# VectorE's norms and edge steps moved behind the second unit of a shot, masks split between VectorE and GpSimd, scatter dealt evenly over the tiles

**Profiler page.** The page is one execution under the profiler, slowest core; times in us unless marked ns, Lnnn a source line. Parts: engine busy times, 40 slices in busy tenths (PEclk is TensorE's granted clock), DMA queues, the critical chain, the costliest instruction groups (busy, mean ns, idle before and its releaser), DMA issues. The chain is left out here.

```text
span 4853.8 us, 106163 instructions
## 1 busy us (share of the span) xinstructions
PE 4657.3 (96%) x41612; PEld 3253.9 (67%) x41612; DVE 3661.4 (75%) x6947; ACT 2853.7 (59%) x5313; POOL 1985.1 (41%) x2463
## 2 busy tenths in 40 slices
PE   7999999999999999989999889999999998989999
PEld 5666766667777677766666656666666666656666
DVE  7988888986666666679998777877787757846555
ACT  6888988889999899878888811111111113122111
POOL 1111111117777777731010067777777771200000
PEclk9999999999999999999999989999999999999999
DMA  3211221111121112111111042121221220132553
GB/s 100 65 56 61 63 60 53 52 48 55 54 55 55 46 52 57 53 53 48 55 46 48 29 108 60 56 56 56 56 59 54 56 50 29 36 117 104 204 199 148
DMA packets 220176, 329.26 MB, mean 68 GB/s; under 512 B 84256, under 2 KB 149024, under 8 KB 216480
## 3 DMA queue, kind: packets, MB, share of 16 engines
q1 hardware_dynamic: 168000, 295.04, 18.5%
q0 software_dynamic: 49152, 26.63, 3.4%
q10 hardware_dynamic: 2528, 0.79, 0.1%
HBM read 201.80 MB, written 103.74 MB: 63 GB/s over the span
## 5 line engine op out<-in xcount | busy, mean ns | idle before, releaser
L491 DVE CUSTOM_DVE_ANT_0 sc<-ps,mb 128x1024 f32<-128x1024 f32 x1024 | 1245.9, 1221 | 485.6 <-PE ps L765 282.6
L402 ACT ACTIVATE pT<-ps 128x512 f32<-128x512 f32 x2048 | 1112.3, 598 | 237.0 <-PE ps L774 233.5
L971 ACT ACTIVATE x_hid<-x_ps,x_b 128x512 f32<-128x512 f32 x512 | 350.9, 687 | 1477.8 <-PE x_ps L962 1477.7
L394 ACT ACTIVATE sc<-sc,top 128x1024 f32<-128x1024 f32 x1024 | 1182.9, 1155 | 48.3 <-DVE top L491 44.2
L774 PEld LDWEIGHTS ps<-ident,sc 128*128 128x128 f32 x8192 | 896.1, 141 | 454.1 <-issue 436.3
L774 PE MATMUL ps<-ident,sc 128*128 128x128 f32 x8192 | 1108.2, 278 | 0.5 <-ACT pT L402 0.5
L1124 POOL DMA_INDIRECT m_G<-tab_scratch,m_arena x768 | 905.7, 1179 | 263.1 <-issue 226.0
L962 PE MATMUL x_ps<-x_xT,x_w 128*128 128x512 f32 x2048 | 925.4, 599 | 18.7 <-PEq L1486 10.5
L980 PE MATMUL x_ps<-x_w,x_hid 128*128 128x256 f32 x4096 | 937.2, 381 | 0.0
L980 PEld LDWEIGHTS x_ps<-x_w,x_hid 128*128 128x128 f32 x4096 | 765.9, 190 | 151.0 <-issue 59.6
L315 POOL DMA_INDIRECT cells_scratch<-skey,sidx x624 | 618.9, 992 | 216.0 <-issue 216.0
(11 more groups left out here) (235 smaller groups left out, 4522.8 us busy)
## 6 DMA issues: line engine op xcount, KB each, us to landing
adjb<-in_adj SPq DMA_DIRECT2D x128, 512.0 KB
early_scratch<-x_y SPq DMA_DIRECT2D x92, 512.0 KB
l_early<-early_scratch SPq DMA_DIRECT2D x23, 2048.0 KB, 8.4
xb<-in_x SPq DMA_DIRECT2D x128, 128.0 KB, 3.9
qd<-qf SPq DMA_DIRECT2D x128, 128.0 KB
x_scratch<-xb SPq DMA_DIRECT2D x128, 128.0 KB
xnT_scratch<-xn2T SPq DMA_DIRECT2D x32, 512.0 KB, 4.6
x_xT<-xnT_scratch SPq DMA_DIRECT2D x32, 512.0 KB, 5.3
```

Source lines behind the costliest of these rows:

```text
L394: act.activation(sc[:, u % SCR, :], sc[:, u % SCR, :], ACT.Exp, bias=top[:, u % 16:u % 16 + 1], scale=-1.0, accum_out=den[:, u % 16:u % 16 ...
L402: act.activation(pT[:, u % PTR, half * 512:half * 512 + 512], ps[:, T0 + half, :], ACT.Copy).then_inc(s_pc, 1)
L491: dve.tensor_tensor_reduce(out=sc[:, u % SCR, :], in0=ps[:, at:at + 2, :].rearrange("p b n -> p (b n)"), in1=mb[:, T % 4, :], scale=1.0, s ...
L971: act.activation(self.hid[:, n % 2, f, :], self.ps[:, f % 2, :], ACT.Gelu, bias=self.b1[:, n % NE, f:f + 1]).then_inc(self.s_act, 1)
```

**Old kernel.**

| what | value |
|---|---|
| median of 3 runs | 4857.08 us (4853.83 to 4857.93) |
| profiled execution | 4855.54 us, span 4853.8 us |
| PE, DVE, ACT, POOL busy in 200 to 1100 us (segments and part of rows) | 869.3, 796.4, 804.2, 114.0 of 900 us |
| the same in 1100 to 2100 us (mostly scatter) | 991.1, 654.8, 907.2, 765.4 of 1000 us |
| the same in 2100 to 2760 us (buckets, slots, end of attention) | 614.6, 578.5, 575.1, 65.6 of 660 us |
| granted TensorE clock in 2100 to 2120 us | 0.73 |
| the mask on VectorE (L473), one | 689 ns |

**Reference program.**

```python
x = x + gnn(layernorm(x), adj, ...)     # x: 16 x 1024 x 256, adj: 16 x 1024 x 1024 int32
x = x + ffn(layernorm(x), ..., edge_index)

def gnn(x, adj, ...):                   # dense attention under the mask, 8 heads of 32
    Q, K, V = proj(Wq, bq), proj(Wk, bk), proj(Wv, bv)
    scores = einsum('bhnd,bhmd->bhnm', Q, K) * 32 ** -0.5
    scores = where(adj[:, None] == 0, -inf, scores)
    out = einsum('bhnm,bhmd->bhnd', softmax(scores), V)
    return out.transpose(0, 2, 1, 3).reshape(b, n, 256) @ Wo.T + bo

def ffn(x, W_gat, att_src, att_dst, ..., edge_index):   # 1048576 edges
    h = (x_flat @ W_gat).reshape(M, 4, 4)
    a_src, a_dst = (h * att_src).sum(-1), (h * att_dst).sum(-1)
    ...                                 # softmax over the edges of a node, scatter-add of messages
    scores = layernorm(agg, gamma, beta).reshape(M, 4, 4).mean(1)
    # top 2 of 4 experts, softmax weights g; each expert: gelu(x @ W1 + b1) @ W2 + b2
    return sum(g[..., None] * expert(x))
```

**Modification.**

- VectorE: the second norm goes from unit 2 of a tile to unit 3, the first norm from unit 4 to unit 5, the mask from unit 6 to unit 7. These are the second units of a shot.
- The edge steps, one unit's share in every unit before, are dealt over the eight units as 1, 1, 0, 2, 1, 0, 1, 2.
- The masks of tiles outside the scatter are made by GpSimd; in the scatter (the "cells" graphs) VectorE makes them. Each engine has a semaphore of its own.
- The four operations for the attention coefficients of a graph, done in one place before, are done one in a unit, in four units; the store of the table goes one tile later.
- The buckets begin two tiles after the end of the scatter, not one.
- The scatter's 624 indirect DMAs are dealt 13 to a tile, where one or two whole groups of 8 fell to a tile.

The renaming of one semaphore's declaration is left out here.

```diff
@@ -177,6 +178,15 @@
         def bank_of_projection(n):
             return T0 + n % 2 if n < KQ_LEAD else B7
 
+        def masked_by_pool(j):
+
+            return j >= 2 and EDGE_WORK[(j - 2) // TN] != "cells"
+
+        def masked(j):
+
+            mine = masked_by_pool(j)
+            return s_mask[mine], sum(masked_by_pool(n) == mine for n in range(j + 1))
+
         def of_kq(n):
 
             return n // 8, ("k0", "q0", "k1", "q1")[n % 8 // 2], n % 2
@@ -196,7 +206,7 @@
             def load_adj(j):
                 b, t = j // TN, j % TN
                 if j >= 2:
-                    sp.wait_ge(s_mask, j - 1)
+                    sp.wait_ge(*masked(j - 2))
                 sp.dma_start(adjb[:, j % 2, :], d.adj[b, t * P:(t + 1) * P, :]).then_inc(s_adj[j % 2], 16)
 
             def duplicate(n):
@@ -246,7 +256,7 @@
 
             load_segment(0)
             load_segment(1)
-            for T in range(TILES + 6):
+            for T in range(TILES + 7):
                 at = T - EDGE_WORK.index("buckets") * TN
                 if at == 0:
                     load_cells(0)
@@ -269,7 +279,7 @@
                     half = j // 4
                     sp.wait_ge(s_xn2T, j + 1)
                     sp.dma_start(d.xnT[half // 2, :, :, half % 2 * 512:half % 2 * 512 + 512], xn2T[:, half % 2, :, :]).then_inc(s_xnTo[half % 2], 16)
-                j = T - 5
+                j = T - 6
                 if 0 <= j < TILES and j % TN == TN - 1:
                     b = j // TN
                     sp.wait_ge(s_tabs, b + 1)
@@ -301,7 +311,13 @@
                 pool.wait_ge(s_xn, j + 1)
                 pool.tensor_tensor(xb[:, j % (2 * TN), :], xb[:, j % (2 * TN), :], bo[:, :], ALU.add).then_inc(s_xbo, 1)
 
-            def scatter(k):
+            def make_mask(j):
+                pool.wait_ge(s_adj[j % 2], times(j, 2))
+                if j >= 4:
+                    pool.wait_ge(s_mx, H * (j - 3))
+                pool.tensor_scalar(mb[:, j % 4, :], adjb[:, j % 2, :], 0, -MASKED, ALU.is_equal, ALU.mult).then_inc(s_mask[1], 1)
+
+            def stage_keys(k):
                 b = k % 2
                 if k >= 2:
                     pool.wait_ge(s_scat[b], 16 * WORD * (k // 2))
@@ -311,9 +327,13 @@
                 pool.tensor_copy(skey[:, b, :], row[:, k * WORD:(k + 1) * WORD]).then_inc(s_stage, 1)
                 pool.wait_ge(s_stage, before + 2)
                 pool.tensor_tensor(dummy[:, 1:2], dummy[:, 0:1], dummy[:, 0:1], ALU.add).then_inc(s_stage, 1)
-                for c in range(WORD):
-                    pool.indirect_dma_start(d.cells, bass.IndirectOffsetOnAxis(ap=sidx[:, b, c:c + 1], axis=0), skey[:, b, c:c + 1], None,
-                                            bounds_check=P * CELLS - 1, oob_is_err=False).then_inc(s_scat[b], 16)
+
+            def scatter(m):
+                b, c = m // WORD % 2, m % WORD
+                if c == 0:
+                    stage_keys(m // WORD)
+                pool.indirect_dma_start(d.cells, bass.IndirectOffsetOnAxis(ap=sidx[:, b, c:c + 1], axis=0), skey[:, b, c:c + 1], None,
+                                        bounds_check=P * CELLS - 1, oob_is_err=False).then_inc(s_scat[b], 16)
 
             setup(1, pool.memset(ident[:, :], 0.0))
             setup(2, pool.affine_select(out=ident[:, :], in_=ident[:, :], compare_op=ALU.not_equal, fill=1.0, base=0,
@@ -345,12 +365,14 @@
                     invert_deviation(0, T + LN_LEAD + 1)
                 if T + LN_LEAD < TILES:
                     add_bo(T + LN_LEAD)
+                if T + 2 < TILES and masked_by_pool(T + 2):
+                    make_mask(T + 2)
                 if first <= T < first + slots_of:
                     if T == first:
                         pool.wait_ge(s_placed, 1)
                         pool.wait_ge(s_empty, 16 * NBSEG)
-                    for k in range(GROUPS * (T - first) // slots_of, GROUPS * (T - first + 1) // slots_of):
-                        scatter(k)
+                    for m in range(ROW_CAP * (T - first) // slots_of, ROW_CAP * (T - first + 1) // slots_of):
+                        scatter(m)
                     if T == first + slots_of - 1:
                         for b in range(2):
                             pool.wait_ge(s_scat[b], 16 * WORD * (GROUPS // 2))
@@ -470,7 +492,7 @@
 
             def make_mask(j):
                 dve.wait_ge(s_adj[j % 2], times(j, 2))
-                dve.tensor_scalar(mb[:, j % 4, :], adjb[:, j % 2, :], 0, -MASKED, ALU.is_equal, ALU.mult).then_inc(s_mask, 1)
+                dve.tensor_scalar(mb[:, j % 4, :], adjb[:, j % 2, :], 0, -MASKED, ALU.is_equal, ALU.mult).then_inc(s_mask[0], 1)
 
             def take_values(j):
                 b, t = j // TN, j % TN
@@ -482,7 +504,7 @@
             def mask_and_maximum(u):
                 T = u // H
                 if u % H == 0:
-                    dve.wait_ge(s_mask, T + 1)
+                    dve.wait_ge(*masked(T))
                 if u % 2 == 0:
                     dve.wait_ge(s_sc, u // 2 + 1)
                 if u >= SCR:
@@ -527,13 +549,20 @@
                 if t == 0 and b >= 2:
                     dve.wait_ge(s_tabo[b % 2], 16 * (b // 2))
                 dve.tensor_copy(tab[:, b % 2, t, 0:GC], ps[:, B6, 2 * P:2 * P + GC]).then_inc(s_tab, 1)
-                if t == TN - 1:
-                    dve.wait_ge(s_tab, R + 1)
-                    mine = tab[:, b % 2, :, :]
-                    for n in range(2):
-                        link(dve.tensor_tensor(tmp16[:, :, :], mine[:, :, 0:GC], att[:, n, None, :].to_broadcast([P, TN, GC]), ALU.mult))
-                        link(dve.tensor_reduce(mine[:, :, GC + 4 * n:GC + 4 * n + 4], tmp16[:, :, :].rearrange("p t (h e) -> p t h e", h=4),
-                                               AX_X, ALU.add))
+
+            COEFFICIENTS = (7, 9, 11, 15)
+
+            def coefficients(b, step):
+
+                mine, n = tab[:, b % 2, :, :], step // 2
+                if step == 0:
+                    dve.wait_ge(s_tab, TN * (b + 1))
+                if step % 2 == 0:
+                    link(dve.tensor_tensor(tmp16[:, :, :], mine[:, :, 0:GC], att[:, n, None, :].to_broadcast([P, TN, GC]), ALU.mult))
+                else:
+                    link(dve.tensor_reduce(mine[:, :, GC + 4 * n:GC + 4 * n + 4], tmp16[:, :, :].rearrange("p t (h e) -> p t h e", h=4),
+                                           AX_X, ALU.add))
+                if step == 3:
                     dve.sem_inc(s_tabs, 1)
 
             def note_left(step, values):
@@ -639,28 +668,33 @@
                     if step == BSEG_CAP // 4 + 1:
                         dve.sem_inc(s_bucket, 1)
 
+            BUCKET_LAG = 2 * H
+            SHARES = (1, 1, 0, 2, 1, 0, 1, 2)
+
             def edges_within(b, u):
+
                 work = EDGE_WORK[b]
+                u, end = u // H * H + sum(SHARES[:u % H]), u // H * H + sum(SHARES[:u % H + 1])
                 if work == "segments":
-                    first, end = SEGMENTS[b]
+                    first, last = SEGMENTS[b]
                     each = 7 + SEG_CAP // 4
-                    for m in range((end - first) * each * u // 64, (end - first) * each * (u + 1) // 64):
+                    for m in range((last - first) * each * u // 64, (last - first) * each * end // 64):
                         segment_step(first + m // each, m % each)
                 elif work == "rows":
                     each = 2 * len(ROWS) + 17
-                    for m in range(each * u // 64, each * (u + 1) // 64):
+                    for m in range(each * u // 64, each * end // 64):
                         if m < 2 * len(ROWS):
                             merge(ROWS, m)
                         else:
                             place_keys(m - 2 * len(ROWS))
                 elif work == "buckets":
-                    each, turns = 2 + BSEG_CAP // 4, 64 * EDGE_WORK.count("buckets") - H
-                    at = (b - EDGE_WORK.index("buckets")) * 64 + u - H
-                    for m in range(NBSEG * each * max(at, 0) // turns, NBSEG * each * max(at + 1, 0) // turns):
+                    each, turns = 2 + BSEG_CAP // 4, 64 * EDGE_WORK.count("buckets") - BUCKET_LAG
+                    at = (b - EDGE_WORK.index("buckets")) * 64 - BUCKET_LAG
+                    for m in range(NBSEG * each * max(at + u, 0) // turns, NBSEG * each * max(at + end, 0) // turns):
                         bucket_step(m // each, m % each)
                 elif work == "slots":
                     each = 2 * len(MERGES)
-                    for m in range(each * u // 64, each * (u + 1) // 64):
+                    for m in range(each * u // 64, each * end // 64):
                         merge(MERGES, m, bitonic=8)
 
             for j in range(TN):
@@ -687,7 +721,7 @@
             first_norm(TN + 2)
             first_measure(LN_LEAD)
             dve.wait_ge(s_ready, 2)
-            for T in range(TILES + 5):
+            for T in range(TILES + 6):
```

(15 more changed lines are left out.)

**Outcome.** The kernel now needs 1.5% less time.

The changed kernel took 4783.61 us (median of 4 runs, 4782.58 to 4784.42), the one before 4856.61 us beside it: ratio 0.9852 (95% interval 0.9840 to 0.9864), 73 us less. The profiled execution has a span of 4782.0 us.

The account below looks back on a forecast made before the run. TensorE was taken to bound the attention phase, its idle time there ending with VectorE. The terms 11 + 1 + 31 + 1 = 44 us gave 4857 - 44 = 4813 us; predicted 4814 us, range 4788 to 4836 us.

Parts of the forecast that it names:

- The mechanism: Attention phase: VectorE's other work leaves the gap between the two units and falls while TensorE writes scores.
- the one long stop: Where the buckets begin: a single TensorE stop of 10.8 us, which the later start of the buckets should remove.
- its lowered clock: After the stop where the buckets begin: a microsecond or two of lowered clock goes with it, counted as 1 us.
- the even scatter: Scatter, 1100 to 2100 us: can remove little, as TensorE was busy for 991 of 1000 us; counted as 1 us.
- the halving: Attention, outside the single stop: about half of TensorE's 62.7 us of waits goes, 31 us, as VectorE remains nearly full.
- the other waits, 62.7 us: TensorE's waits for VectorE's extremes: 30.0 us in segments and rows, 43.5 us from scatter's end, less the 10.8 us stop.
- Two edge steps behind a norm in unit 3: VectorE, unit 3 of a tile: they will at times delay the next pair, a reason to count only half.
- new waits of about 0.5 us a tile: Slower side: pairs behind loaded units 3 and 7 open these waits on 128 tiles, eating the gain; slower 0.04.
- The 4885 us: Whole kernel: the slower side's end, if GpSimd's masks slow VectorE or come late and new waits open; slower 0.04.
- The later start of the buckets: Behind the scatter: should remove the single 10.8 us stop and a microsecond or two of lowered clock; 11 + 1 us.
- GpSimd had room: GpSimd, segments and rows: room for masks, since it waited 789.6 of 900 us for VectorE's variance.

**Why the prediction was wrong.**

The direction and the place of the gain were right, its size was not: 73 us where 44 were forecast, and 4783.61 us lies below the range of 4788 to 4836 us. The mechanism was right and the sizes failed. The sum had three terms: 31 us for half of TensorE's waits other than the one long stop, 12 us for that stop with its lowered clock, and 1 us for the even scatter. Measured, in the same order, were 54.5 us, 8.3 us (4.4 us of it in the tile with the stop) and 11.2 us. The step that failed most is the halving.

**The main cause, rightly named.** TensorE writes the scores of a shot into the banks that VectorE has still to read, so it waits for the maximum of the second unit. What VectorE does between the two units of a shot delays that maximum; what it does behind the second falls into the time in which TensorE writes scores. With only the norms and the mask put behind the second unit and the edge steps dealt anew, and nothing else changed, the kernel took 4806.81 us beside 4856.09 us, 49 us less; with only this put back into the changed kernel it took 4829.76 us, 46 us more. TensorE's wait for the maximum in 200 to 1100 us was 30.0 us before, 7.5 us with the order alone, 23.3 us with all but the order, 2.8 us with all.

In the timeline of VectorE before (start us, us, engine, line, operation; idle time in brackets), the stretch in which units 2 and 3 of a tile are read:

```profile
604.36 1.23 DVE L491 CUSTOM_DVE_ANT_0 sc<-ps,mb 128x1024 f32<-128x1024 f32 x1
...
605.51 0.41 DVE L522 TENSOR_SCALAR xn<-xb,mv,rstd 128x256 f32<-128x256 f32 x1
605.84 0.42 DVE L453 BATCH_NORM_STATS2 stats<-xb 128x6 f32<-128x256 f32 x1
606.30 0.18 DVE L454 BATCH_NORM_AGGREGATE mv<-stats 128x2 f32<-128x6 f32 x1
606.39 0.66 DVE L547 MAX8 kept<-a_live 128x8 f32<-128x512 f32 x1
607.09 1.22 DVE L491 CUSTOM_DVE_ANT_0 sc<-ps,mb 128x1024 f32<-128x1024 f32 x1
```

and after:

```profile
584.26 1.22 DVE L513 CUSTOM_DVE_ANT_0 sc<-ps,mb 128x1024 f32<-128x1024 f32 x1
...
585.41 1.22 DVE L513 CUSTOM_DVE_ANT_0 sc<-ps,mb 128x1024 f32<-128x1024 f32 x1
...
586.55 0.41 DVE L544 TENSOR_SCALAR xn<-xb,mv,rstd 128x256 f32<-128x256 f32 x1
586.88 0.42 DVE L475 BATCH_NORM_STATS2 stats<-xb 128x6 f32<-128x256 f32 x1
587.33 0.18 DVE L476 BATCH_NORM_AGGREGATE mv<-stats 128x2 f32<-128x6 f32 x1
587.43 0.66 DVE L576 MAX8 kept<-a_live 128x8 f32<-128x512 f32 x1
...
588.21 0.68 DVE L576 MATCH_REPLACE8 a_live<-kept,a_live 128x512 f32<-128x512 f32 x1
589.31 1.23 DVE L513 CUSTOM_DVE_ANT_0 sc<-ps,mb 128x1024 f32<-128x1024 f32 x1 [0.42 <-DVE a_live L576]
```

Before, the second norm, the statistics and an edge step lie between the two maxima, which start 2.73 us apart (604.36 and 607.09). After, nothing lies between them, they start 1.15 us apart (584.26 and 585.41), and the norm, the statistics and two edge steps follow while TensorE writes scores. Not all work left the gaps: the new shares of edge steps keep one each in units 0, 4 and 6. In tiles 12 to 39 the two maxima of a shot start 1.87, 2.73, 2.78 and 2.53 us apart before (medians, the four shots of a tile in order) and 1.88, 1.15, 1.93 and 1.88 us after.

**"Of the other waits, 62.7 us, I take off about half, 31 us": far too small.** Of these waits 2.8 and 11.5 us are left in the same stretches, so 48 us are gone and not 31 (the first 200 us, where the same wait fell too, are outside both stretches). The reason given for the half was that VectorE remains nearly full. It does, and that matters little: in 200 to 1100 us VectorE was busy for 796.4 us before, 813.6 us with the order alone and 793.5 us after, while the wait fell by three quarters with the order alone and by nine tenths with all of the change. The wait came from where the work stood, not from how much there was. In the time from tile to tile, the stages of segments, rows and slots gained 38.8 us and the buckets from their fifth tile on 15.7 us, together 54.5 us. The bound could be read from the trace before: the tiles of the scatter, in which VectorE has no edge steps, took 20.74 us nearly all, those of the segments and rows 21.6 us on average ((859.8 + 178.0) / 48); over 48 tiles that is 42 us, of which 35.5 came. The half was a guess that no row supported. Two edge steps behind a norm in unit 3, named as a brake, did not act as one: new waits of about 0.5 us a tile were the fear, and after the change TensorE is idle in front of scores for 19.1 us in 128 tiles, 0.15 us a tile with every cause together. The 4885 us named as the end of the way to the slower side rests on no sum.

**"The even scatter can remove little, 1 us": too small.** The scatter's tiles gained 11.2 us. Of TensorE's 1000 us in 1100 to 2100 us before, the 9 that were not busy were nearly all this loss, as the trace of before has it:

```profile
PE ps L765 <- DVE top L491: 8.8, 5, 1.9
```

The five waits sit in five long tiles out of 48. A tile gets one or two whole groups of 8 indirect DMAs; in these five GpSimd was held up by them, its inverse deviation came late, and VectorE stood between two maxima waiting for it (14.3 us in 8 waits). With whole groups put back into the changed kernel it took 4789.86 us, and its scatter tiles 6.3 us more; with the order put back and the even dealing kept they took 5.0 us more. So about half of this gain is the even dealing, and the rest VectorE's new order, in which the second norm, late or not, stands behind the second unit. GpSimd's work per tile did stay the same, as forecast; its distribution was what counted.

**"The later start of the buckets should remove the single stop of 10.8 us": too large.** I counted 12 us with the clock; the tile shrank by 4.4 us, from 34.1 to 29.7, and the four tiles behind the scatter together by 8.3. The stop had more than one cause, and with VectorE's wait for the end of the scatter gone, the next came forward: the sync queue issues the load of x behind the wait for the scatter and for GpSimd's mask, which GpSimd makes only when the scatter is done, and VectorE waited 6.7 us for x. TensorE stopped once for 5.8 us, where it had stopped for 10.8. With that one mask on VectorE and the loads put ahead of the wait, the tile took 22.0 us and the kernel 4775.33 us; with all masks on VectorE and the loads left alone the tile took 23.6 us, so most of the stop that was left came with GpSimd's mask. With the buckets back at one tile behind the scatter the changed kernel took 4783.44 us, the same: the tile took 5.8 us longer, and the buckets, spread over one more tile, gave 3.9 us back; where the rest, 2 us, went is not settled.

**The masks.** That GpSimd had room, and that its masks would not slow VectorE, was right: the maximum takes 1223 ns, 1221 before. All masks back on VectorE cost 6 us (4789.46 us): 12 us in segments and buckets less the 6 us by which the long tile then shrinks. The mask itself, one input of 128x1024 int32, a comparison and a product, written as bf16, takes 3670 ns on GpSimd and 689 ns on VectorE, 5.3 times as long. The Trainium skill ("GPSIMD Engine Reference", section 4.1, Engine selection) calls elementwise operations of GpSimd with one input roughly line-rate; for this one the measurement differs, and it decides.

**Not tried alone** were the coefficients, one operation in a unit. The fourth tile behind the scatter, in which all four of them stood, took 25.0 us before, 23.1 us with the order alone and 21.0 us after; that the four steps caused the difference is an inference from these tiles.

**"A microsecond or two of lowered clock": not gained.** Around the stop before (busy times by engine, PE first, then the granted clock, DMA share, GB/s):

```profile
2107.00:2109.00 2.00, 0.00 (x0) 0.00 (x0) 0.00 (x0) 0.40 (x1) 1.50 (x2) 1.00 0.02 1
2109.00:2117.00 8.00, 0.00 (x0) 0.00 (x0) 1.96 (x4) 0.00 (x0) 3.83 (x8) 0.50 0.48 150
2117.00:2123.00 6.00, 5.57 (x55) 3.64 (x59) 5.49 (x15) 3.39 (x6) 0.79 (x2) 0.53 0.10 32
```

and after:

```profile
2075.00:2079.00 4.00, 0.00 (x0) 0.00 (x0) 0.00 (x0) 0.76 (x2) 0.00 (x0) 0.92 0.92 257
2079.00:2085.00 6.00, 4.80 (x70) 4.45 (x71) 3.30 (x8) 1.53 (x4) 5.05 (x4) 0.50 0.01 2
2085.00:2100.00 15.00, 14.82 (x151) 10.26 (x150) 12.70 (x27) 14.02 (x28) 0.89 (x3) 0.99 0.27 72
```

A lowered clock costs only what TensorE works at it. My estimate from these rows is the busy time times the missing share of the clock: 5.57 x 0.47 = 2.6 us before and 4.80 x 0.50 = 2.4 us after. The shorter stop brought the clock down too, so nothing was gained there. By the Trainium skill ("TensorE: Matmul & The Clock Gate", Part 1) the array runs at 1.2 or at 2.4 GHz and falls to the lower after idle time; the trace agrees: the granted clock stood at 1.00 when the stop of 10.8 us began, at 0.50 in its last 8 us, and was still at 0.53 on average in the next 6 us, in most of which TensorE worked again.

**What to carry to other kernels.**

Where one engine waits for the last of several results of another, look at what the other engine does between these results and move it behind the last; that can pay fully even if the engine stays 90% busy. Take the duration of an undisturbed tile as the floor and sum what the other tiles have above it: that bounds the gain stage by stage, and shows single long tiles that shares of busy time hide. A stretch can look full and still hold such a loss: here 8.8 us in five waits, in 1000 us of which TensorE was busy for 991. Before counting a single long stop as won, list everything that is released at its end, the loads issued behind it in the same queue too.

**What the runs showed of the hardware.**

The mask of 128x1024 int32 to bf16 takes 3670 ns on GpSimd and 689 ns on VectorE. With masks GpSimd was busy for 289 us in 200 to 1100 us, without them for 114 us, and VectorE's maximum stayed as long as it was (1223 ns, 1221 before). After a stop of 5.8 us of TensorE its granted clock was as low (0.50) as after one of 10.8 us.
